# A graph layer's layer-norm stage: each partition takes seven neighbouring rows of a chunk instead of seven rows 128 apart

## The chip, the cores and the metric

The kernel runs on one core of one Trainium2 chip. The metric is the device time of one execution in microseconds (us). Before the change it is 2406.7 us, the median of three runs (2405.5 to 2409.09 us). One further execution was profiled.

## What is computed

A node table `x` of 6250 rows by 256 columns (fp32) goes through a layer norm, a relational graph convolution over 206250 edges with 16 edge types, a linear-attention branch, and a small mixture-of-experts block. Cut to what matters here:

```python
xn = _layernorm(x, axis=-1)                       # per row: (x - mean) / sqrt(var + eps)
x = x + gnn(xn, edges, edge_type, ...) + mix(xn, ...)
x = x + ffn(_layernorm(x, axis=-1), ...)

def gnn(x, edge_index, edge_type, W_rel, W_self, bias):
    xw = einsum('nd,rdh->nrh', x, W_rel)
    agg = segment_sum(xw[src, edge_type], dst)    # messages gathered by edge
    return relu(agg + x @ W_self + bias)
```

Only the first line concerns the change: the normalised rows are written once to a table in DRAM (`table`, 6272 rows, each row stored as two fp16 halves, a rounded value and what the rounding left, 1 KB in all), and everything after it reads that table.

## The kernel before

The node rows are padded to 49 tiles of 128 rows (`P` = 128, `T` = 49, `TAIL` = 106 rows in the last tile). The work falls into a prologue and a long steady part.

The prologue normalises `x` in seven chunks of seven tiles each (`CH` = 7, so 896 rows; `NC_P` = 7). A chunk is loaded by `ln_in`, which puts row `j*128 + p` of the chunk into partition `p`, slot `j`. On VectorE `ln_dve` takes the statistics of the seven slots (L762, L766), waits for the square root of ScalarE (L572), and scales (L775). ScalarE makes the rounded half (L576), GpSimd the rest (L452), and `ln_out` stores the chunk into `table` (L274). There are two chunk buffers (`buf` 0 and 1); each has its own load semaphore `x_in` and its own store semaphore `tab_out`. Loads and stores of all chunks are issued by SyncE, in the order of its program, on one queue (q1 in the profile).

Between the chunks the prologue sorts out which edges belong to which group of 64 nodes. SyncE first loads the sorted destinations as 125 rows of 1650 numbers (L253), copies three edge arrays to padded ones in DRAM (L283), and ScalarE's queue (q10) loads a shifted copy of the destinations, again as 125 rows (L587). GpSimd fetches one row per group (L456), then three windows of 2304 numbers for each of 98 groups (L465, on GpSimd's queue q0; 98 pieces of 9216 bytes for each of the three arrays). VectorE waits for these three windows after chunk 3 and before chunk 4 (L809), ScalarE before its work on them (L600).

The last chunk (chunk 6) is not full: 874 rows are left. `ln_in` loads six full tiles first (L260), then waits for `pad_made` and loads the 106 rows of the last tile (L263). `pad_made` comes from VectorE (L823): once chunk 4, the last user of buffer 0 before chunk 6, has been scaled, it sets partitions 96 to 127 of the last slot to zero. On VectorE that stands ahead of chunk 5 and chunk 6.

After the store of chunk 6, SyncE issues the loads of the relation weights (L297). GpSimd starts the steady part when all stores have landed: from then on it issues 1764 gathers (L495), each fetching 128 rows of `table` by index. TensorE sums the gathered rows with one-hot matmuls (L1271), applies the relation weights (L1285 to L1293), and the attention and expert blocks run in between. The steady part addresses `table` by row number only.

Of the kernel before, what the change touches and what calls it, by code (L numbers as in the profile page):

```python
# [14 lines left out]
P = 128  # L15
# [3 lines left out]
N = 6250  # L19
E = 206250  # L20
T = -(-N // P)
TAIL = N - (T - 1) * P
# [16 lines left out]
CH = 7  # L39
# [55 lines left out]
def build(nc, x, src, dst, etype, w_rel, w_self, g_bias, w_qkv, b_qkv, w_out, b_out, s_w1, s_b1,  # L95
# [3 lines left out]
    with ctx:  # L99
# [3 lines left out]
        def sem(name):  # L103
            return ctx.enter_context(nc.semaphore(name))


        table = nc.dram_tensor("table", (NP, 2 * D), F16).ap()
# [72 lines left out]
        def chunk(flat, width):  # L180
            return flat.rearrange("p (a b) -> p a b", b=width)

        xc = (chunk(ring_f[:, 0:CH * D], D), chunk(s_f[:, 0:CH * D], D))
# [53 lines left out]
        s = {n: sem(n) for n in names}  # L237
        x_in, tab_out, rel_in = ([s[f"{n}{buf}"] for buf in range(2)] for n in ("x_in", "tab_out", "rel_in"))
# [7 lines left out]
        NC_P = T // CH  # L246
        CHUNKS = (NC_P - NC_P // 2, NC_P // 2)
        assert NC_P == 7


        @block.sync
        def _(sp):
# [3 lines left out]
            def ln_in(n, buf):  # L256
                c = 2 * n + buf
                own = xc[buf]
                if isinstance(c, int) and c == NC_P - 1:
                    sp.dma_start(own[:, 0:CH - 1, :], x[(NC_P - 1) * CH * P:(T - 1) * P, :]  # L260
                                 .rearrange("(j p) d -> p j d", p=P)).then_inc(x_in[buf], 16)
                    sp.wait_ge(s["pad_made"], 1)
                    sp.dma_start(own[0:TAIL, CH - 1, :], x[(T - 1) * P:N, :]).then_inc(x_in[buf], 16)  # L263
                else:
                    sp.dma_start(own, x[bass.ds(c * (CH * P), CH * P), :]
                                 .rearrange("(j p) d -> p j d", p=P)).then_inc(x_in[buf], 16)

            def ln_out(n, buf, fetch=True):
                c = 2 * n + buf
                if fetch:  # L270
                    sp.wait_ge(s["xn_ready"], c + 1)
                    ln_in(n + 1, buf)
                sp.wait_ge(s["lo_ready"], c + 1)
                sp.dma_start(table[bass.ds(c * (CH * P), CH * P), :].rearrange("(j p) d -> p j d", p=P),  # L274
                             tabc[buf]).then_inc(tab_out[buf], 16)

            ln_in(0, 0)
            sp.dma_start(group_c[:, :], c_group).then_inc(s["search_in"], 16)
            sp.dma_start(ident[:, :], c_ident).then_inc(s["search_in"], 16)
            ln_in(0, 1)  # L280

            for k, (full, own) in enumerate(((dst_p, dst), (src_p, src), (typ_p, etype))):
# [6 lines left out]
            with sp.Fori(0, NC_P // 2 - 1) as k:  # L289
                ln_out(k, 0)  # L290
                ln_out(k, 1)
            def rel_load(k):

                h, r0 = k * RH // R, k * RH % R
                if k >= 2:
                    sp.wait_ge(s["rel_lo"], k - 1)
                sp.dma_start(wstage[k % 2], w_rel[r0:r0 + RH, h * P:(h + 1) * P, :].rearrange("r p c -> p r c"))\  # L297
                  .then_inc(rel_in[k % 2], 16)

            ln_out(NC_P // 2 - 1, 0)  # L300
            sp.dma_start(wq_s, w_qkv.rearrange("(h p) c -> p h c", p=P)).then_inc(s["mixing_in"], 16)
            sp.dma_start(wo_s, w_out.rearrange("(h p) c -> p h c", p=P)).then_inc(s["mixing_in"], 16)
# [442 lines left out]
        def _(dve):  # L745
# [9 lines left out]
            def ln_dve(n, buf):  # L755
                c = 2 * n + buf
                last = isinstance(n, int) and c == NC_P - 1
                dve.wait_ge(x_in[buf], (n + 1 + last) * 16)
                K = 2 * CH + 1
                base = c * K  # L760
                for j in range(CH):
                    dve.bn_stats(st[:, j, :], xc[buf][:, j, :]).then_inc(s["dve_p"], 1)  # L762
                dve.wait_ge(s["dve_p"], base + CH)
                dve.memset(carrier[:, :], 0.0)
                for j in range(CH):
                    dve.bn_aggr(mv[:, j, :], st[:, j, :]).then_inc(s["dve_p"], 1)  # L766
                dve.wait_ge(s["dve_p"], base + 2 * CH)
                dve.nop().then_inc(s["ln_done"], 1)
                dve.wait_ge(s["sd_ready"], c + 2)
                dve.reciprocal(rstd[:, :], rstd[:, :]).then_inc(s["dve_p"], 1)  # L770
                dve.wait_ge(s["dve_p"], base + 2 * CH + 1)
                if not isinstance(n, int) or n:
                    dve.wait_ge(s["lo_ready"], c - 1)
                for j in range(CH):
                    ins = dve.tensor_scalar(xnc[buf][:, j, :], xc[buf][:, j, :], mv[:, j, 0:1], rstd[:, j:j + 1],  # L775
                                            ALU.subtract, ALU.mult)
                ins.then_inc(s["xn_ready"], 1)
# [42 lines left out]
            ln_dve(2, 0)  # L820

            dve.wait_ge(s["xn_ready"], NC_P - 2)
            dve.memset(xc[0][96:P, CH - 1, :], 0.0).then_inc(s["pad_made"], 1)  # L823
            ln_dve(2, 1)
            ln_dve(NC_P // 2, 0)

# [675 lines left out]
```

## Time and profile before

| what | value |
|---|---|
| median of three runs | 2406.7 us |
| the profiled execution | 2404.67 us, of which the span of the profile is 2403.1 us |
| busy: TensorE matmul / GpSimd / VectorE / ScalarE | 82% / 73% / 52% / 28% of the span |
| prologue, up to the first gather of L495 | about 105 us |
| DMA over the whole span | 317.80 MB in 171597 packets |

A DMA is cut into packets, each one contiguous run of bytes; a packet is called a piece below. "Share of 16 engines" is the time that the packets of a queue took, summed over the core's 16 DMA engines, as a share of 16 times the stretch. A share of 6.25% is therefore one engine that is always busy; packets of one engine can overlap, so shares can go a little over 100%.

### The profile page before, as it was taken

The page shows a single profiled execution, that of the slowest core. Times are in us where ns is not written, and L with a number is a line of the kernel's source. Part 1 is how long each engine was busy: PE and PEld are TensorE (multiplying, and loading weights), DVE is VectorE, ACT ScalarE, POOL GpSimd, SP SyncE. Part 2 cuts the span into 40 slices and gives each one's busy share as a digit, 9 for nine tenths or more (in the row PEclk, how much of TensorE's full clock was granted, in tenths as well). Part 3 has the DMA queues.
Part 4 walks back from the last instruction along what each step waited for, and adds up shares of the span by engine and source line. Part 5 has one row for each costly group of instructions (what it writes and reads, how often), then busy time and mean ns, then how long its engine had stood idle before and what let it go on. Part 6 is the DMA issues. An engine that isn't in the chain of part 4 may idle for free.

```text
span 2403.1 us, 51193 instructions
## 1 busy us (share of the span) xinstructions
PE 1973.3 (82%) x17028; PEld 1598.2 (67%) x17028; DVE 1258.6 (52%) x4513; ACT 682.2 (28%) x1708; POOL 1747.4 (73%) x1836
## 2 busy tenths in 40 slices
PE   0268878878878888989998988998998988998997
PEld 0246656556656667777777777786786777777775
DVE  5755645554564555454454455465465454454452
ACT  1322222221221222233233233233232232232232
POOL 2477777777777777777777777777777777777771
PEclk9679999999999999899999999899999998998997
DMA  8654444444444444444444444444444444444441
GB/s 250 200 147 139 144 129 135 144 132 128 143 140 130 139 139 124 133 128 120 134 124 119 133 126 121 124 135 120 123 136 118 125 134 120 123 135 119 124 133 23
DMA packets 171597, 317.80 MB, mean 132 GB/s; under 512 B 38444, under 2 KB 113967, under 8 KB 171147
## 3 DMA queue, kind: packets, MB, share of 16 engines
q0 software_dynamic: 85184, 234.68, 34.8%
q1 hardware_dynamic: 84664, 81.19, 10.7%
q10 hardware_dynamic: 1638, 0.84, 0.1%
q14 instruction: 88, 0.72, 0.1%
q8 instruction: 23, 0.38, 0.1%
HBM read 284.60 MB, written 34.46 MB: 133 GB/s over the span
## 4 chain that ended last, share of the span: by engine, by line
PE 39%; POOL 30%; issue 12%; DMA 8%; DVE 8%; ACT 2%; DVEq 0%; POOLq 0%; ACTq 0%; SPq 0%
POOL ring L495 30%; PE bank L1290 11%; PE bank L1271 8%; DMA ring<-table,idx_now 5%; PE bank L1293 5%; PE bank L1285 3%; PE bank L1313 2%; DVE hot L913 2%; PE bank L1407 1%; DVE s_lo L932 1%; PE bank L1432 1%; PE bank L1421 1%; DMA work<-L_gnn_W_rel 1%; DMA wr<-typ_p,ei 1%; PE bank L1402 1%
## 5 line engine op out<-in xcount | busy, mean ns | idle before, releaser
L495 POOL DMA_INDIRECT ring<-table,idx_now x1764 | 1704.8, 966 | 531.2 <-issue 498.0
L1271 PE MATMUL bank<-hot,ring 128*128 128x192 f16 (+9 forms) x8232 | 757.7, 246 | 255.8 <-DMA ring<-table,idx_now 211.8
L1271 PEld LDWEIGHTS bank<-hot,ring 128*128 128x128 f16 x8232 | 632.2, 101 | 357.7 <-issue 153.8
L913 DVE TENSOR_SCALAR hot<-iota,key_now,hot_v 128x128 f16<-128x128 f16 (+5 forms) x1772 | 513.0, 347 | 39.0 <-PE bank L1271 17.5
L1290 PE MATMUL bank<-wr,s_hi 128*128 128x256 f16 x3136 | 371.6, 278 | 0.0
L1290 PEld LDWEIGHTS bank<-wr,s_hi 128*128 128x128 f16 x3136 | 314.3, 100 | 58.1 <-issue 9.6
L932 DVE SCALAR_TENSOR_TENSOR s_lo<-s_hi,bank 128x512 f16<-128x512 f16 x392 | 250.2, 678 | 33.7 <-ACT s_hi L629 33.4
L629 ACT ACTIVATE s_hi<-bank 128x512 f16<-128x512 f32 x392 | 211.6, 592 | 181.9 <-PE bank L1271 181.2
L1293 PE MATMUL bank<-wr,s_lo 128*128 128x256 f16 x1568 | 187.2, 273 | 0.0
L1293 PEld LDWEIGHTS bank<-wr,s_lo 128*128 128x128 f16 x1568 | 153.4, 98 | 17.7
L941 DVE SCALAR_TENSOR_TENSOR u_g<-bank,x_g 128x256 f32<-128x256 f32 x49 | 20.7, 422 | 270.4 <-PE bank L1293 260.7
L964 DVE SCALAR_TENSOR_TENSOR work<-work,bank 128x256 f16<-128x256 f16 x49 | 20.2, 412 | 259.7 <-ACT work L639 259.7
L717 ACT ACTIVATE work<-bank,b_col 128x128 f32<-128x128 f32 x49 | 18.0, 367 | 416.3 <-PE bank L1424 414.1
L639 ACT ACTIVATE work<-bank 128x256 f16<-128x256 f32 x49 | 18.8, 383 | 321.2 <-PE bank L1304 321.2
L1159 DVE TENSOR_TENSOR work<-work,bank 128x256 f32<-128x256 f32 x49 | 20.6, 421 | 166.7 <-ACT work L719 166.7
L1407 PE MATMUL bank<-work,ew 128*128 128x128 f32 x784 | 99.1, 281 | 0.0
L1407 PEld LDWEIGHTS bank<-work,ew 128*128 128x128 f32 x784 | 95.3, 199 | 0.0
L1285 PE MATMUL bank<-wown,xnt_g 128*128 128x512 f16 x294 | 92.9, 464 | 0.0
L696 ACT ACTIVATE work<-bank 128x256 f32<-128x256 f32 x49 | 18.8, 383 | 204.6 <-PE bank L1392 204.6
L692 ACT ACTIVATE stat<-stat,eps_ln 128x1 f32<-128x1 f32 x49 | 14.4, 294 | 212.8 <-DVE stat L1118 202.4
L1313 PE MATMUL bank<-wkq,work 128*128 128x512 f16 x294 | 72.0, 381 | 0.0
L709 ACT ACT_TABLE_LOAD x49 | 62.9, 1283 | 0.9
(203 smaller groups left out, 2002.9 us busy)
## 6 DMA issues: line engine op xcount, KB each, us to landing
ring<-table,idx_now POOLq DMA_INDIRECT x1764
work<-table SPq DMA_DIRECT2D x49, 128.0 KB
xnt_d<-work SPq DMA_DIRECT2D x49, 128.0 KB
xnt_g<-xnt_d SPq DMA_DIRECT2D x49, 128.0 KB
q2nt_d<-work SPq DMA_DIRECT2D x49, 128.0 KB
work<-q2nt_d SPq DMA_DIRECT2D x49, 128.0 KB
x_g<-x SPq DMA_DIRECT2D x48, 128.0 KB
u_d<-u_g SPq DMA_DIRECT2D x48, 128.0 KB
```

The costliest lines, as they stand in the source:

```text
L495: pool.indirect_dma_start(ring[:, b, :], None, own, bass.IndirectOffsetOnAxis(ap=idx_now[:, parity, b:b + 1], axis=0), oob_is_err=False)\
L629: act.activation(s_hi[:, h, :, n0:n0 + BANK_N], banks[2 * q + h][:, :].rearrange("p (n r) -> p r n", r=R), ACT.Copy, scale=1.0 / SCALE).th ...
L709: act.activation(gate[:, 4:8], gate[:, 0:4], ACT.Exp, bias=stat[:, 8:9], accum_out=stat[:, 9:10]).then_inc(s["p_exp"], 1)
L913: dve.tensor_scalar(hot[:, b % OH, 0:w], iota16[:, lo * R:hi * R], key_now[:, b:b + 1], hot_v[:, b % BLOCKS:b % BLOCKS + 1], ALU.is_equal, ...
L932: dve.scalar_tensor_tensor(s_lo[:, h, :, n0:n0 + BANK_N], s_hi[:, h, :, n0:n0 + BANK_N], -SCALE, banks[2 * q + h][:, :].rearrange("p (n r) ...
L1271: last = mm(banks[2 * q + h][:, (l - q * BANK_N) * R:(r - q * BANK_N) * R], ring[:, b, part * D + h * P:part * D + (h + 1) * P], hot[:, b ...
L1285: mm(GB[:, :], xnt_g[:, part, h, :], wown16[:, w, h, :], start=False, stop=False)
L1290: mm(GB[:, D:2 * D], s_hi[:, h, r, :], wr[:, w, h, r, :], start=False, stop=False)
L1293: last = mm(GB[:, D:2 * D], s_lo[:, h, r, :], wr[:, 2, h, r, :], start=False, stop=(h == H - 1 and r == R - 1))
L1313: last = mm(B5[:, :], xnt_m[:, part * D + h * P:part * D + (h + 1) * P], wkq16[:, w, h, :], start=False, stop=(h == H - 1 and w == 2))
L1402: last = mm(B6[:, j * P:(j + 1) * P], sw1[:, h, j * P:(j + 1) * P], xn2t[:, h * P:(h + 1) * P], start=(h == 0), stop=(h == H - 1))
L1407: last = mm(B5[:, j * P:(j + 1) * P], ew1[:, h, j, :], xn2t[:, h * P:(h + 1) * P], start=(h == 0), stop=(h == H - 1))
```

## The change

A chunk's 896 rows are dealt to the partitions in blocks: partition `p` now holds rows `7p` to `7p + 6`. Loads and stores of a chunk use the same dealing, so `table` holds what it held. For each partition the seven rows lie side by side in DRAM and in the SBUF, and one piece of 7 KB takes the place of seven of 1 KB.

The 874 rows of the last chunk now fill partitions 0 to 123 (`LAST_P` = 124) and six slots of partition 124 (`LAST_J` = 6). The rest lies in partitions 124 to 127 and not in the last slot, so the zeroing covers all seven slots of partitions 96 to 127, and the whole load of the chunk waits for it.

```diff
+        LAST_P, LAST_J = divmod(N - (NC_P - 1) * CH * P, CH)
+        assert 96 <= LAST_P < P and LAST_J
...
                 if isinstance(c, int) and c == NC_P - 1:
-                    sp.dma_start(own[:, 0:CH - 1, :], x[(NC_P - 1) * CH * P:(T - 1) * P, :]
-                                 .rearrange("(j p) d -> p j d", p=P)).then_inc(x_in[buf], 16)
                     sp.wait_ge(s["pad_made"], 1)
-                    sp.dma_start(own[0:TAIL, CH - 1, :], x[(T - 1) * P:N, :]).then_inc(x_in[buf], 16)
+                    sp.dma_start(own[0:LAST_P, :, :], x[(NC_P - 1) * CH * P:(NC_P - 1) * CH * P + LAST_P * CH, :]
+                                 .rearrange("(p j) d -> p j d", j=CH)).then_inc(x_in[buf], 16)
+                    sp.dma_start(own[LAST_P:LAST_P + 1, 0:LAST_J, :],
+                                 x[(NC_P - 1) * CH * P + LAST_P * CH:N, :].rearrange("(p j) d -> p j d", p=1))\
+                      .then_inc(x_in[buf], 16)
                 else:
                     sp.dma_start(own, x[bass.ds(c * (CH * P), CH * P), :]
-                                 .rearrange("(j p) d -> p j d", p=P)).then_inc(x_in[buf], 16)
+                                 .rearrange("(p j) d -> p j d", p=P)).then_inc(x_in[buf], 16)
...
-                sp.dma_start(table[bass.ds(c * (CH * P), CH * P), :].rearrange("(j p) d -> p j d", p=P),
+                sp.dma_start(table[bass.ds(c * (CH * P), CH * P), :].rearrange("(p j) d -> p j d", p=P),
                              tabc[buf]).then_inc(tab_out[buf], 16)
...
             dve.wait_ge(s["xn_ready"], NC_P - 2)
-            dve.memset(xc[0][96:P, CH - 1, :], 0.0).then_inc(s["pad_made"], 1)
+            dve.memset(xc[0][96:P, :, :], 0.0).then_inc(s["pad_made"], 1)
```

The order of instructions changes in one place only. On SyncE, around the load of the last chunk, the program before reads (each row is one DMA with its destination, source and shape; `ring` is the memory of buffer 0):

```order
27 L260 DMA ring<-x 128x6x256 [waits xn_ready]
28 L263 DMA ring<-x 106x256 [waits pad_made]
29 L274 DMA table<-ring 128x7x512 [waits lo_ready]
30 L301 DMA work<-L_mix_W_qkv 128x2x768
31 L302 DMA work<-L_mix_W_out 128x2x256
```

and the changed program reads:

```order
27 L264 DMA ring<-x 124x1792 [waits pad_made,xn_ready]
28 L266 DMA ring<-x 1x1536
29 L279 DMA table<-ring 128x3584 [waits lo_ready]
30 L306 DMA work<-L_mix_W_qkv 128x2x768
31 L307 DMA work<-L_mix_W_out 128x2x256
```

The wait for `pad_made` has moved ahead of the large load, which now has 124 rows of 1792 numbers. The stores and the other loads stand where they stood.

On VectorE, between the scaling of chunk 4 and the statistics of chunk 5, the changed program reads (`ring` again buffer 0, `s_hi` buffer 1):

```order
50 L780 TENSOR_SCALAR ring<-ring,mv,rstd 128x256 x6
51 L828 MEMSET ring 32x1792 [waits xn_ready]
52 L767 BN_STATS st<-s_hi 128x6 [waits x_in1]
53 L767 BN_STATS st<-s_hi 128x6 x6
54 L769 MEMSET carrier 128x1 [waits dve_p]
```

Nothing moved here; row 51 was a memset of 32x256 before.

## Rows read from the trace of the kernel before

**Rows 1.** The page: the chain that ended last by engine, and the costliest group.

```profile
PE 39%; POOL 30%; issue 12%; DMA 8%; DVE 8%; ACT 2%; DVEq 0%; POOLq 0%; ACTq 0%; SPq 0%
...
L495 POOL DMA_INDIRECT ring<-table,idx_now x1764 | 1704.8, 966 | 531.2 <-issue 498.0
```

**Rows 2.** Waits of GpSimd: what for, us in total, times, longest.

```profile
POOL ring L495 <- PE bank L1271: 18.4, 62, 0.3
```

**Rows 3.** The chain that ended last, 0 to 200 us: start, us, what.

```profile
1.44 13.67 DMA ring<-x
...
39.46 19.80 DMA wr<-typ_p,ei
...
94.47 6.26 DMA work<-L_gnn_W_rel
```

**Rows 4.** Timeline 0 to 130 us: start, us, engine, line, operation, idle before.

```profile
47.43 8.69 SPq L274 DMA_DIRECT2D table<-ring  x1
...
62.23 4.52 POOL L452 TENSOR_TENSOR work<-s_lo,work 128x1792 f16<-128x1792 f32 x1 [14.97 <-ACT work L576]
...
63.22 3.56 DVE L813 TENSOR_TENSOR gate<-wr,group_c 98x18 f32<-98x18 f32 x1
...
66.82 0.18 DVE L815 TENSOR_TENSOR gate<-wr,group_c 98x18 f32<-98x18 f32 x1
...
73.49 0.37 SPq L260 DMA_DIRECT2D ring<-x  x1
...
73.58 0.27 DVE L823 MEMSET ring<- 32x256 f32 x1
...
73.92 0.39 SPq L263 DMA_DIRECT2D ring<-x  x1
...
80.85 2.38 DVE L762 BATCH_NORM_STATS2 st<-ring 128x6 f32<-128x256 f32 x7
...
82.57 3.40 ACT L606 ACTIVATE idx_t<-bank 128x392 int32<-128x392 f32 x5
...
83.36 0.48 DVE L766 BATCH_NORM_AGGREGATE mv<-st 128x2 f32<-128x6 f32 x6
...
85.75 0.27 ACT L572 ACTIVATE rstd<-mv,eps_ln 128x7 f32<-128x7 f32 x1
...
94.05 0.38 SPq L274 DMA_DIRECT2D table<-ring  x1
...
104.70 0.21 POOL L479 COPY idx_now<-idx_t 128x36 int32<-128x36 int32 x1 [10.68 <-issue]
```

**Rows 5.** DMA queues from 36.5 to 39.5 us: packets, MB, share of 16 engines.

```profile
q1 hardware_dynamic: 634, 0.64, 60.2%
q10 hardware_dynamic: 60, 0.38, 31.2%
```

**Rows 6.** The same from 42 to 48 us.

```profile
q0 software_dynamic: 152, 1.15, 92.0%
q10 hardware_dynamic: 22, 0.13, 9.0%
q1 hardware_dynamic: 27, 0.03, 2.6%
```

**Rows 7.** The same from 78.4 to 79.8 us.

```profile
q1 hardware_dynamic: 61, 0.06, 13.5%
```

**Rows 8.** The same from 9 to 10.5 us.

```profile
q1 hardware_dynamic: 142, 0.31, 71.5%
```

**Rows 9.** The same from 69 to 70.5 us.

```profile
q1 hardware_dynamic: 510, 0.52, 103.1%
```

**Rows 10.** DMA from 73 to 78 us: GB/s in 40 slices of 0.125 us.

```profile
GB/s 0 0 0 0 0 0 0 0 0 0 0 0 90 180 57 164 49 16 25 8 74 147 279 377 393 385 393 393 377 385 385 393 385 377 361 336 230 82 49 41
```

**Rows 11.** Timeline of VectorE around 145 us: another memset.

```profile
145.24 0.48 DVE L887 MEMSET work<- 128x512 f32 x1 [0.17 <-DVE bias_part L885]
```

**Rows 12.** Waits 0 to 140 us: what for, us in total, times, longest.

```profile
ACT work L576 <- DMA table<-work: 15.3, 1, 15.3
```

## The prediction, as it was written before the changed kernel ran

> **What bounds the kernel now.** I read the page first, then GpSimd's waits, then the chain of waits of the first 200 us, then the timeline of the prologue, and last the DMA queues in short windows.
>
> The page shows that GpSimd's 1764 gathers take 0.97 us each with 0.28 us of issue between two [rows 1]; 1764 times 1.25 is 2203 us of 2403. In all these gathers GpSimd waited for TensorE only 18.4 us, never longer than 0.3 at once [rows 2]. So the steady part is an unbroken row of gathers that does not care how `table` was written; the change can only move the moment at which that row begins. The first index copy stands at 104.70 [rows 4], and each us by which it moves is a us at the end. The whole question lies in the prologue.
>
> The prologue's chain runs through the first chunk's load (13.67 us), the fetch of the edge windows (19.80 us, landing at 59.3), then VectorE's chunks 4, 5 and 6, the store of chunk 6 at 94.05 and the weight loads issued behind it [rows 3, 4]. GpSimd's start and the weights hang on that one store.
>
> **The change part by part.** All shifts are of the store at 94.05, made against the profiled execution's 2404.67 us (span 2403.1 and 1.6 around it), which lies 2.0 us under the median 2406.7; the shift is then added to the median.
>
> *The bytes themselves.* A quiet stretch of 1 KB pieces has 510 in 1.5 us at 103.1%, so 16 x 1.5 x 1.031 / 510 = 0.0485 us a piece [rows 9]. The 6.6 KB pieces on q10 took 16 x 3 x 0.312 / 57.6 = 0.26 us (0.38 MB over 6600 bytes gives the 57.6), or 25.4 bytes per ns [rows 5]. Seven KB are then 0.28 us against 7 x 0.0485 = 0.34. A chunk is 56 small or 8 large pieces on each engine, 2.7 against 2.25 us: 0.4 us less for each transfer. Only two transfers stand on the chain. In the first chunk's load those 0.4 us are bounded by the 125-row load queued ahead of it on five engines and by its neighbours, -2 to +1; I take 0. The last store gives -0.4.
>
> *The edge windows (39.46 to 59.3).* Here the queues meet. From 42 to 48 us q0 has 1.15 MB, about 125 pieces, in 16 x 6 x 0.92 = 88 engine-us: 0.71 us each, 13.0 bytes per ns, half the rate of rows 5 [rows 6]. In the same six us q10 and q1 moved 22 and 27 pieces, nearly the same number, though their sizes differ more than six times [rows 6]: where queues meet on an engine, it seems to take one piece of each in turn. Then a 1 KB piece, 0.05 us, becomes a 7 KB piece, 0.28 us, at every turn. The 294 pieces of the three windows are 18 on each engine, and q1 has a store, a load and another store waiting, 24 pieces on each engine, so nearly every turn pays: 18 x 0.23 = +4.1 us. Upwards, if large pieces run at half rate too, 18 x (0.55 - 0.05) = +9. Downwards, the store of chunk 1 held ScalarE for 15.3 us [rows 12] and SyncE stuck for 8.69 us in issuing one store [rows 4]; if eight pieces an engine clear this jam, a dozen pieces of the window may run at full rate, 12 x (0.71 - 0.36) = -4. I take +4, the row of rows 6 with its equal counts being the nearest.
>
> *A stall that goes.* VectorE's little L813 took 3.56 us, its twin L815 0.18; it ran beside GpSimd's L452 of chunk 3, from 62.23 to 66.75 [rows 4]. That L452 was late only because ScalarE waited 15.3 us for the store of chunk 1. Of eight pieces an engine, that store should be done by about 50, L452 before the windows land, and L813 alone: -3.4. If the store stays late, 0.
>
> *The zeroing.* 0.27 us for 256 columns and 0.48 for 512 [rows 4, 11], so 0.27 + 6 x 0.21 = 1.55 us for 1792. VectorE's chunk 5 and the whole last load stand behind it: +1.3, contained in the next term.
>
> *The last chunk's load.* Before, it was issued at 73.49, ahead of the zeroing, and was used at 80.85 with no wait [rows 4]. How many engines carry it now? The 125-row load on q10 keeps 31.2% of 16 engines busy, which is 5 [rows 5]; the 106-row tail keeps 13.5%, which is 2 [rows 7]; 128-row transfers fill all 16 [rows 9]. 5 and 2 are the largest divisors of 125 and 106 up to 16. For 124 that is 4: 31 pieces one after the other on each of four engines, with twelve idle.
> [...]
> A piece of 7168 bytes costs 0.28 us at the rate of rows 5, so 31 are 8.7 us; at the half rate of rows 6 it is 0.55 and 17.1 us. Between these, the stretch from 9 to 10.5 us, in which a 125-row load was most of the traffic, moved 0.31 MB in 17.2 engine-us, 18.1 bytes per ns [rows 8]: 0.40 us a piece, 12.3 us. I take 12.3, as it is the same kind of load with little beside it. From the memset's start: 1.55 for it, 0.1 to the issue, 2.0 until data flow (issued at 73.49, flowing fully from 75.9, first bytes at 74.5 [rows 4, 10]), 12.3, 0.1 to land: 16.0 us. Before, the statistics began 80.85 - 73.58 = 7.3 us after the memset. So +8.7; with 8.7 us of load +5.1, with 17.1 us +13.5.
>
> *A wait that goes.* In chunk 6 ScalarE's square root began at 85.75 although VectorE was ready at 83.84, because five index copies were in its way [rows 4]. With the chunk later, they are done: -1.9. Were they still in the way, 0.
>
> Sum: 0 + 4 - 3.4 + 8.7 - 1.9 - 0.4 = +7.0. In this execution 2411.7; on the median 2413.7 us.
>
> **The rivals.**
>
> *Four engines at full rate, and windows hardly later.* For it: q10's pieces ran at 25.4 bytes per ns beside a store [rows 5], and nothing else runs during the last load. Against it: rows 8. With +1 for the windows: 1 - 3.4 + 5.1 - 1.9 - 0.4 = +0.4, 2407 us, no change that can be told: the measurement tells about 0.2%, 4.8 us.
>
> [...]
> [...]
>
> *The load uses all 16 engines and is hidden*, so the change does what it says. Then only the zeroing stays: 4 - 3.4 + 1.3 - 0.4 = +1.5, 2408 us. Against it: rows 5 and 7.
>
> *Faster.* Again 16 engines, and the jam on q1 clears so that the windows land 4 us earlier; this decides from the point at which the windows land before 58 us. -4 - 3.4 + 1.3 - 0.4 = -6.5, 2400 us. For it: the 8.69 us that SyncE stuck and the 15.3 us of ScalarE. Against it: equal counts in rows 6, and the divisors.
>
> **How the numbers follow.** The forecast gets 0.30, full rate 0.27, hindrance 0.25, 16 engines hidden 0.10, faster 0.08. The forecast's own range is 2409 to 2418 (windows 0 to +6, load 11 to 15 us). Slower by over 0.2% needs +4.8: three quarters of the forecast (0.23), nearly all of hindrance (0.24), little of the others (0.06): 0.53. Faster: 0.06 of its case and 0.02 of full rate with windows early: 0.08. The rest, 0.39, is within 0.2%. The range of 8 in 10 reaches from 2403 (full rate, windows 3 us early) to 2420 (hindrance with windows at +6).
>
> **What would show it.** In the new profile: the 124-row load at about 25% of 16 engines for 8 to 17 us, VectorE idle before chunk 6's statistics and the load named as releaser; L813 at 0.2 us; the edge windows landing at about 63; the memset at 1.55 us; the index copy of GpSimd at about 112. I am wrong if the last load fills 16 engines, if the windows land before 58, or if the time moves by more than the first index copy does, since then something in the steady part changed.

## The result, and the profile after

The medians of seven runs each are 2409.09 us before and 2417.63 us after. The ratio is 1.0032, with a 95% interval from 1.0021 to 1.0044. The changed kernel is slower by 8.5 us; the interval reaches from 5 to 10.6 us. The forecast was 2413.7 us, which is 7.0 us above the median before that was known then. In the profiled execution of the changed kernel the span is 2418.2 us and the time 2419.77 us.

Lines have moved down by 5. The costliest group of the page is still the row of gathers, as in [rows 1]:

```profile
L500 POOL DMA_INDIRECT ring<-table,idx_now x1764 | 1712.3, 971 | 530.9 <-issue 499.2
```

So the place to look is again the moment at which this row begins. Two steps of the chain of waits in the prologue (columns: start, us, what) answer to [rows 3]; the second is new, since before the last chunk's load was not waited for:

```profile
39.75 21.65 DMA wr<-typ_p,ei
...
74.60 14.84 DMA ring<-x
```

The timeline of the changed kernel in the prologue (start, us, engine, line, operation, idle time before) answers to [rows 4]:

```profile
47.71 0.35 SPq L279 DMA_DIRECT2D table<-ring  x1
...
51.44 3.57 POOL L457 TENSOR_TENSOR work<-s_lo,work 128x1792 f16<-128x1792 f32 x1 [3.90 <-ACT work L581]
...
61.43 1.42 DVE L814 TENSOR_SCALAR wr<-wr,group_c 98x2304 f32<-98x2304 int32 x1 [11.80 <-DMA wr<-typ_p,ei]
...
65.36 0.18 DVE L818 TENSOR_TENSOR gate<-wr,group_c 98x18 f32<-98x18 f32 x1
...
72.64 1.55 DVE L828 MEMSET ring<- 32x1792 f32 x1 [0.43 <-DVE ring L780]
...
74.27 0.28 SPq L264 DMA_DIRECT2D ring<-x  x1
...
78.03 0.44 SPq L306 DMA_DIRECT2D work<-L_mix_W_qkv  x1
...
89.46 2.39 DVE L767 BATCH_NORM_STATS2 st<-ring 128x6 f32<-128x256 f32 x7 [9.23 <-DMA ring<-x]
...
92.55 0.30 ACT L577 ACTIVATE rstd<-mv,eps_ln 128x7 f32<-128x7 f32 x1 [7.29 <-DVEq L773]
...
100.88 0.36 SPq L279 DMA_DIRECT2D table<-ring  x1
...
111.25 0.21 POOL L484 COPY idx_now<-idx_t 128x36 int32<-128x36 int32 x1 [10.39 <-issue]
```

Read it from below. GpSimd's first index copy stands at 111.25 and not at 104.70: +6.55. The last store stands at 100.88 and not at 94.05: +6.83. The statistics of chunk 6 begin at 89.46 and not at 80.85, and VectorE has waited 9.23 us for the load of `ring`, where before it did not wait. Up to that point the prologue is not late: the zeroing starts at 72.64, 0.94 us *earlier* than before, because the edge windows land 2.1 us later (61.43 against 59.29) while the small comparison (L818, L813 before) takes 0.18 us and not 3.56. It is alone now: GpSimd's piece of chunk 3 runs from 51.44 to 55.0 and not beside it, since ScalarE does not wait 15.3 us for the store of chunk 1. SyncE too is no longer stuck in the issue of a store (0.35 us at 47.71 against 8.69); e7 and e11 below show that this is not what held ScalarE.

That the last load runs on few engines is seen in the DMA queues of the changed kernel from 76 to 78 us (packets, MB, share of 16 engines), before other transfers come in:

```profile
q1 hardware_dynamic: 25, 0.18, 26.9%
```

Four engines that are always busy are 25%. The same query from 84 to 88 us, with the weight loads that were issued from 78.03 on beside it:

```profile
q1 hardware_dynamic: 502, 0.85, 108.4%
```

All 16 engines are full there, with 0.85 MB in 4 us: 213 GB/s.

### The profile page after: what moved, and what is told of

Its sections match the earlier page's. It is cut to its first block, busy times and chain, and to the rows that moved or that the text cites. A ratio compares the mean times of both kernels' runs of the same rounds, so it can differ in the third digit from the quotient of the medians.

```text
span 2418.2 us, 51194 instructions
## 1 busy us (share of the span) xinstructions
PE 1981.8 (82%) x17028; PEld 1608.1 (66%) x17028; DVE 1252.5 (52%) x4513; ACT 683.1 (28%) x1708; POOL 1754.2 (73%) x1836
## 3 DMA queue, kind: packets, MB, share of 16 engines
q1 hardware_dynamic: 73918, 81.19, 10.5%
## 4 chain that ended last, share of the span: by engine, by line
PE 38%; POOL 32%; issue 13%; DMA 8%; DVE 7%; ACT 1%; DVEq 0%; POOLq 0%; ACTq 0%; SPq 0%
POOL ring L500 32%; PE bank L1295 10%; PE bank L1276 8%; DMA ring<-table,idx_now 6%; PE bank L1298 5%; PE bank L1290 3%; PE bank L1318 2%; PE bank L1412 2%; DVE hot L918 2%; DMA ring<-x 1%; PE bank L1407 1%; DVE s_lo L937 1%; PE bank L1437 1%; DMA wr<-typ_p,ei 1%; PE bank L1426 1%
## 5 line engine op out<-in xcount | busy, mean ns | idle before, releaser
L946 DVE SCALAR_TENSOR_TENSOR u_g<-bank,x_g 128x256 f32<-128x256 f32 x49 | 20.6, 421 | 259.4 <-PE bank L1298 259.4
L1164 DVE TENSOR_TENSOR work<-work,bank 128x256 f32<-128x256 f32 x49 | 20.6, 421 | 166.8 <-ACT work L724 166.8
L1412 PEld LDWEIGHTS bank<-work,ew 128*128 128x128 f32 x784 | 100.4, 207 | 0.0
```

The lines of the kernel that those rows point to most:

```text
L1412: last = mm(B5[:, j * P:(j + 1) * P], ew1[:, h, j, :], xn2t[:, h * P:(h + 1) * P], start=(h == 0), stop=(h == H - 1))
```

## The experiments

Twelve runs were made, of eleven kernels (e12 repeats e8). Times are compared with the kernel before on the same chip in the same hour, whose median was 2404.4 us in the first group of four, 2404.4 in the second, 2403.8 in the third and 2404.45 in one run beside the last. Starts of instructions are compared with [rows 4].

**The last load on 16 engines** (e1). The 124 rows are cut so that 112 rows can go to 16 engines (16 times 7):

```diff
-                    sp.dma_start(own[0:LAST_P, :, :], ...)
+                    for p0, p1 in ((0, 112), (112, LAST_P)):
+                        sp.dma_start(own[p0:p1, :, :], ...)
...
-                dve.wait_ge(x_in[buf], (n + 1 + last) * 16)
+                dve.wait_ge(x_in[buf], (n + 1 + 2 * last) * 16)
```

> The changed kernel, but the 124-row load of the last chunk is two DMAs, of 112 rows (a multiple of 16) and 12 rows; zeroing, order and all pieces of 7 KB stay. Theory (the four engines that carry 124 rows are the loss): the load takes 2 to 3 us of flow and lands by about 79, VectorE's wait before chunk 6's statistics (9.2 us in the changed kernel) falls under 0.5 us, but the square root is again behind the index copies (back +1.9); the store of chunk 6 goes from 100.88 to about 93.6, the first index copy from 111.25 to about 104.3, the time to that of the kernel before within 2 us. Rival 1 (the wide zeroing and the order are the loss): the store stays at 99 or later, the time at +8. Rival 2 (the steady part got slower by itself, since the gathers ran from 105.5 to 2351.0 before and from 112.0 to 2365.0 after, 7.5 us longer): the store moves as in the theory, but the gathers still take 2253 us from first to last and the time stays +6 or more.

Measured: 2405.04 us, ratio to before 1.0004 (0.9995 to 1.0013). The whole loss is gone. Its timeline:

```profile
74.79 0.78 SPq L265 DMA_DIRECT2D ring<-x  x2
...
80.67 2.38 DVE L768 BATCH_NORM_STATS2 st<-ring 128x6 f32<-128x256 f32 x7
...
85.57 0.26 ACT L578 ACTIVATE rstd<-mv,eps_ln 128x7 f32<-128x7 f32 x1
...
93.86 0.36 SPq L280 DMA_DIRECT2D table<-ring  x1
...
104.19 0.21 POOL L485 COPY idx_now<-idx_t 128x36 int32<-128x36 int32 x1 [10.36 <-issue]
```

The load is issued half a microsecond later than in the changed kernel, and still VectorE waits for nothing at 80.67: its work on chunk 5 covers the load. The square root stands 4.90 us behind the statistics again, as before (85.75 against 80.85), where it stands 3.09 behind them in the changed kernel. The DMA queues from 76 to 78 us show what changed:

```profile
q1 hardware_dynamic: 76, 0.54, 80.2%
```

Three times the bytes in the same stretch, 80.2% against 26.9%. From 76.75 to 78 us alone the share is 103.6%: all 16 engines carry the load.

**The last chunk in the old dealing** (e2). Chunks 0 to 5 keep the change; chunk 6 is loaded, zeroed and stored as before:

```diff
-                    sp.wait_ge(s["pad_made"], 1)
-                    sp.dma_start(own[0:LAST_P, :, :], ...)
-                    sp.dma_start(own[LAST_P:LAST_P + 1, 0:LAST_J, :], ...)
+                    sp.dma_start(own[:, 0:CH - 1, :], ...)
+                    sp.wait_ge(s["pad_made"], 1)
+                    sp.dma_start(own[0:TAIL, CH - 1, :], ...)
...
-            dve.memset(xc[0][96:P, :, :], 0.0)
+            dve.memset(xc[0][96:P, CH - 1, :], 0.0)
```

> The changed kernel with the last chunk as it was before (1 KB pieces, six tiles loaded ahead of the zeroing, then 106 rows, only one slot zeroed); chunks 0 to 5 keep their 7 KB pieces. Theory: the load lands about 79.3, the store of chunk 6 at about 92.5 (1.6 us earlier than the 94.05 of before: edge windows +2.1, L813's stall -3.4, the rest small), the first index copy near 103, the time 1 to 2 us under that of before, too little to tell. Rival 1 (the 7 KB pieces in chunks 0 to 5 cost time): store at 95 or later. Rival 2 (steady part): gathers still 2253 us.

Measured: 2404.64 us, ratio 0.9996 (0.9987 to 1.0005). Its timeline:

```profile
61.88 1.42 DVE L813 TENSOR_SCALAR wr<-wr,group_c 98x2304 f32<-98x2304 int32 x1 [12.28 <-DMA wr<-typ_p,ei]
...
80.05 2.37 DVE L766 BATCH_NORM_STATS2 st<-ring 128x6 f32<-128x256 f32 x7
...
93.25 0.38 SPq L278 DMA_DIRECT2D table<-ring  x1
...
103.91 0.21 POOL L483 COPY idx_now<-idx_t 128x36 int32<-128x36 int32 x1 [10.69 <-issue]
```

So six chunks in blocks cost nothing that can be told, and the loss is in the seventh. The first index copy is 0.8 us earlier than before, and 0.9 us later than I expected; about half of that is that the windows are late by 2.6 here and not by 2.1.

**The zeroing alone** (e3). The kernel before, with the wide zeroing and with the whole last load behind it, but in the old dealing, on all engines (90.1% from 76 to 78 us):

```diff
+                    sp.wait_ge(s["pad_made"], 1)
                     sp.dma_start(own[:, 0:CH - 1, :], x[(NC_P - 1) * CH * P:(T - 1) * P, :]
                                  .rearrange("(j p) d -> p j d", p=P)).then_inc(x_in[buf], 16)
-                    sp.wait_ge(s["pad_made"], 1)
...
-            dve.memset(xc[0][96:P, CH - 1, :], 0.0)
+            dve.memset(xc[0][96:P, :, :], 0.0)
```

> The kernel before with only the zeroing widened to seven slots and the load of the last chunk put behind it; all pieces 1 KB. Theory: the six-tile load is issued 1.8 us later and is now on the path: chunk 6's statistics at about 82.4 in place of 80.85, the square root still behind the index copies, the store at about 95.5 in place of 94.05 (+1.4). Rival 1 (zeroing and order are the loss): the store at 99 or later.

Measured: 2400.07 us in its one run. Its timeline:

```profile
57.93 1.42 DVE L809 TENSOR_SCALAR wr<-wr,group_c 98x2304 f32<-98x2304 int32 x1 [8.52 <-DMA wr<-typ_p,ei]
...
72.54 1.55 DVE L823 MEMSET ring<- 32x1792 f32 x1 [0.43 <-DVE ring L775]
...
81.33 2.39 DVE L762 BATCH_NORM_STATS2 st<-ring 128x6 f32<-128x256 f32 x7 [1.20 <-DMA ring<-x]
...
93.24 0.38 SPq L274 DMA_DIRECT2D table<-ring  x1
```

The windows landed 1.36 us earlier in this run, for no reason of the edit, so the distance to them is what counts: the last store is 93.24 - 57.93 = 35.31 us behind the landing, against 94.05 - 59.29 = 34.76 before. The zeroing and the later load cost 0.55 us in that distance, less than the 1.4 expected. They are not the cause.

**The weight loads out of the way** (e4). The changed kernel, with the three weight loads, which SyncE issues after the last load, put behind the scaling of chunk 6. The last load then has no other loads beside it, only stores:

```diff
             ln_out(NC_P // 2 - 1, 0)
-            sp.dma_start(wq_s, ...)
-            sp.dma_start(wo_s, ...)
-            sp.dma_start(wown[:, :, D:2 * D], ...)
             ln_out(NC_P // 2 - 1, 1, fetch=False)
+            sp.wait_ge(s["xn_ready"], NC_P)
+            sp.dma_start(wq_s, ...)
+            sp.dma_start(wo_s, ...)
+            sp.dma_start(wown[:, :, D:2 * D], ...)
             ln_out(NC_P // 2, 0, fetch=False)
```

> The changed kernel with the three weight loads that stand behind the last chunk's load (L306 to L308) moved behind the scaling of chunk 6, so that the last load has the DMA engines almost to itself. If the four engines slow down because other loads run beside them (in the changed kernel the last load met these three from 81 us on): the load lands at about 84.5 in place of 89.4, 31 pieces at 0.28 us, and VectorE's wait falls from 9.2 to about 4.3 us. If the four engines hinder each other: it still lands at 88 or later. The total time says little here, since the three loads then stand ahead of the last store.

Measured: 2409.08 us in one run. Its timeline:

```profile
74.82 0.28 SPq L264 DMA_DIRECT2D ring<-x  x1
...
88.76 2.38 DVE L768 BATCH_NORM_STATS2 st<-ring 128x6 f32<-128x256 f32 x7 [7.99 <-DMA ring<-x]
```

and its DMA queues from 81.5 to 84 us, with nothing beside the four engines:

```profile
q1 hardware_dynamic: 31, 0.22, 24.8%
```

The wait for the load falls from 9.23 to 7.99 us: the weight loads cost 1.2 us of it. Most of the wait stays. In the quiet stretch a piece of 7 KB takes 16 x 2.5 x 0.248 / 31 = 0.32 us on the mean of the four engines. Over the whole load, whose pieces flow from about 75.8 to 88.2, it is 12.4 / 31 = 0.40. That is the pace of the slowest engine, and it includes first pieces that took 0.6 to 1.5 us. The four do not end together. Behind the pieces of a load stand packets of under 512 bytes, of 0.009 us each, and by their number I take them for one from each engine that carried the load: 16 of them stand behind the six-tile load of the kernel before (77.3 to 77.8 us), 2 behind its 106 rows (79.7 to 80.1). I call them closing packets. Here the first such packets after 82 us stand at 85.6, and the last ahead of the statistics at 88.2. Four streams do not all run at the 0.28 that the rate of [rows 5] gives, and they do not all run at half of it either.

**Two engines** (e5), a larger dose of the same cause: 122 rows, whose largest divisor up to 16 is 2, then the other two rows.

```diff
-                    sp.dma_start(own[0:LAST_P, :, :], ...)
+                    for p0, p1 in ((0, 122), (122, LAST_P)):
+                        sp.dma_start(own[p0:p1, :, :], ...)
```

> The changed kernel with the last chunk's load cut into 122 + 2 (+ 1) rows instead of 124 (+ 1). If a load of r rows goes to the largest divisor of r up to 16 in engines (2 for 122), 62 pieces stand one after the other on each of two engines. Theory (the number of engines decides, and engines that carry such a load slow each other in part): with a piece between 0.28 us (alone) and 0.43 us (the 13.3 us of 31 pieces in the changed kernel's profile) the load takes 17 to 27 us instead of 13.3; fewer partners, so I expect 0.33 us and 20.5 us. The share in the first quiet stretch is 12.5% of 16 engines instead of 25%; the statistics of chunk 6 begin near 97 instead of 89.5, the last store near 108 instead of 100.9, the time is 7 us above the changed kernel's, 15 above the kernel before (ratio 1.006). Rival (the size of the pieces or the place of the load behind the zeroing costs the time, not the engines): nothing moves against the changed kernel, statistics at 89.5, ratio 1.003.

Measured: 2418.59 us, ratio 1.0063 (1.0046 to 1.0080). Its timeline:

```profile
73.95 0.69 SPq L265 DMA_DIRECT2D ring<-x  x2
...
95.67 2.38 DVE L768 BATCH_NORM_STATS2 st<-ring 128x6 f32<-128x256 f32 x7 [15.75 <-DMA ring<-x]
...
107.09 0.36 SPq L280 DMA_DIRECT2D table<-ring  x1
```

and its DMA queues from 76.5 to 78 us, which show two engines (12.5%):

```profile
q1 hardware_dynamic: 10, 0.07, 11.8%
```

From the issue to the statistics it takes 21.72 us; less the 1.54 that e4 has outside its load (13.94 - 12.4), that is 20.2 us for 62 pieces, 0.33 us a piece, as expected. In the stretch shown, before the weight loads, it is 16 x 1.5 x 0.118 / 10 = 0.28. The wait is 15.75 us where four engines had 9.23 and sixteen none.

**92 rows and 32 rows** (e6). As e4, with the load cut into 92 and 32 rows. 92 rows still go to four engines (24.7% of 16 below), 92 / 4 = 23 pieces on each. The 32 rows go to all sixteen, two pieces on each: 12 closing packets from 76.3 to 77 us match the other twelve engines. The four then have 25 pieces each, where in e4 they have 31.

```diff
+                    for p0, p1 in ((0, 92), (92, LAST_P)):
+                        sp.dma_start(own[p0:p1, :, :], ...)
```

> As e4_weights_later (nothing else is moved during the last load), but the load is cut into 92 rows and 32 rows (and 1). [...] In e4 the slowest engine took 0.40 us a piece, most pieces 0.27 to 0.28 and about a quarter twice that. [...]

Measured: 2408.22 us in one run. Its timeline:

```profile
74.15 0.66 SPq L265 DMA_DIRECT2D ring<-x  x2
...
84.15 2.38 DVE L769 BATCH_NORM_STATS2 st<-ring 128x6 f32<-128x256 f32 x7 [4.04 <-DMA ring<-x]
```

From the issue at 74.15, with the 1.54 us that e4 has outside its load, 25 pieces would put the statistics at 82.7 with 0.28 us each and at 85.7 with the 0.40 of e4. They stand between, at 84.15: (10.0 - 1.54) / 25 = 0.34 us a piece. This mean does not decide between the two, since it includes the first pieces, which were slow here too (0.5 to 1.2 us each for those that began from 75.04 to 75.86). The DMA queues from 77 to 78.2 us, with nothing beside the four engines, say more:

```profile
q1 hardware_dynamic: 17, 0.12, 24.7%
```

That is 16 x 1.2 x 0.247 / 17 = 0.28 us a piece, where e4 has 0.32, and the closing packets of the four engines stand together, from 82.37 to 82.48, where in e4 they lie between 85.6 and 88.2. So four engines did not slow each other in this stretch, as they seem to in e4. With one run of each that is as far as it goes, and why the two differ is not shown. 25 pieces on an engine instead of 31, each of them quicker, take 3.9 us off the load.

**Which large pieces delay the edge windows** (e7 and e8): e2 with only the loads, or only the stores, of chunks 0 to 5 in blocks. In both, `table` holds the rows of a chunk in another order than the gathers expect, so they serve for times alone.

```diff
 # e7: stores of all chunks as before
-                sp.dma_start(table[...].rearrange("(p j) d -> p j d", p=P), tabc[buf])
+                sp.dma_start(table[...].rearrange("(j p) d -> p j d", p=P), tabc[buf])
 # e8: loads of all chunks as before
-                    sp.dma_start(own, x[...].rearrange("(p j) d -> p j d", p=P))
+                    sp.dma_start(own, x[...].rearrange("(j p) d -> p j d", p=P))
```

> As e2_last_chunk_old (the last chunk in the old dealing), but all stores go in the old dealing too, 896 pieces of 1 KB; only the loads of chunks 0 to 5 have 7 KB pieces. The table then holds the rows of a chunk in another order. The edge windows took 18.4 and 19.8 us where all pieces were of 1 KB, and 21.7 to 22.3 us where all were of 7 KB. During them the store of chunk 1 ends and a load, a store, a load and a store follow. If each kind of large piece takes its turn at its own length, half of the 2.9 us stays: 20.6 us. If only the stores count, 19; if only the loads, 22. The issue of the store of chunk 2 should hold SyncE for several us again (8.7 in the kernel before), ScalarE should wait again for the store of chunk 1 (15.3 us there) and the small comparison beside GpSimd should again take 3.6 us if GpSimd is as late.

> As e2_last_chunk_old, but all loads go in the old dealing, 896 pieces of 1 KB; only the stores of chunks 0 to 5 have 7 KB pieces. The table then holds the rows of a chunk in another order. Edge windows: 20.6 us if both kinds of large piece cost their length at each turn, 22 if only the stores count, 19 if only the loads. ScalarE's wait of 15.3 us for the store of chunk 1 and the 3.6 us of the small comparison should be gone if it is the pieces of the stores that made them.

Measured: 2407.35 and 2400.82 us, one run each. The chain of waits of e7 and its waits (what for, us in total, times, longest):

```profile
40.04 18.40 DMA wr<-typ_p,ei
```

```profile
ACT work L580 <- DMA table<-work: 11.8, 1, 11.8
```

and the chain of e8, in whose waits there is no such row:

```profile
39.11 18.80 DMA wr<-typ_p,ei
```

My 20.6 us missed in both runs: with one kind of large piece alone the windows were as quick as before. What I expected of ScalarE holds: small pieces in the stores bring its wait back, large ones take it away. What I expected of SyncE in e7 did not come: the issue of the store of chunk 2 took 0.40 us, so ScalarE's wait does not come from that hold. GpSimd was not as late as before either (59.35 and not 62.23). The small comparison took 0.17 us, but the instruction ahead of it, beside which GpSimd now ran, took 5.82 us in place of 2.56:

```profile
59.92 5.82 DVE L814 SCALAR_TENSOR_TENSOR wr<-wr 98x2304 f32<-98x2304 f32 x1
```

The stall had moved, and cost 3.3 us again. In e8 the last store stood at 89.31 and the first index copy at 100.00, the earliest so far. That pointed to a version that might be faster than both kernels.

**Chunks 0 to 3 in blocks, chunks 4 to 6 as before** (e9). While the windows are fetched, the stores of chunks 1 to 3 then have 7 KB pieces and the loads of chunks 4 and 5 have 1 KB pieces, as in e8, and the table is in order. Control e10 is the kernel before with the loop written out; e11 is the reverse of e9, with blocks in chunks 4 and 5 alone; e12 is e8 again.

```diff
-                                 .rearrange("(j p) d -> p j d", p=P)).then_inc(x_in[buf], 16)
+                                 .rearrange("(p j) d -> p j d" if c < 4 else "(j p) d -> p j d", p=P)).then_inc(x_in[buf], 16)
...
-                sp.dma_start(table[...].rearrange("(j p) d -> p j d", p=P),
+                deal = "(j p) d -> p j d" if c >= 4 else "(p j) d -> p j d"
+                sp.dma_start(table[...].rearrange(deal, p=P),
...
-            with sp.Fori(0, NC_P // 2 - 1) as k:
+            for k in range(NC_P // 2 - 1):
```

> The kernel before with the new dealing in chunks 0 to 3 alone (SyncE's loop over chunks 0 to 3 is written out, since the shape of a transfer now hangs on the chunk). While the edge windows are fetched, the loads (chunks 4 and 5) then have 1 KB pieces and the stores (chunks 1 to 3) 7 KB pieces, as in e8_stores_only, but the table is in its proper order. Theory from e7 and e8 (windows are as quick as before as long as one of the two kinds has small pieces; large pieces of the stores clear the queue, so ScalarE does not wait for the store of chunk 1 and the small comparison does not stand beside GpSimd): windows 18.8 us and landing near 58, comparison 0.18 us instead of 3.56, last store near 90 (89.3 in e8, 94.05 before), first index copy near 100.5; time 4 us under the kernel before, ratio 0.9983. Rival (e8's early windows were the scatter of one run): windows 20 to 22 us, last store 93 to 94, ratio 1.000.

> The kernel before with SyncE's loop over chunks 0 to 3 written out and nothing else. It is there to say what of e9_first_four_chunks comes from that. No theory expects anything of it: last store 93 to 94.5, windows 18.4 to 19.8 us, the comparison 3.6 us, ratio 1.000.

> The reverse of e9_first_four_chunks: the new dealing in chunks 4 and 5 alone, so that during the edge windows the loads have 7 KB pieces and the stores 1 KB pieces, as in e7_loads_only. If one kind of large piece alone does not delay the windows: 18.4 us as in e7 and landing near 58; ScalarE waits 10 to 15 us for the store of chunk 1, and a stretched instruction of VectorE beside GpSimd costs about 3 us again; last store near 93. If loads of 7 KB delay the windows: 20.5 us or more, last store near 95.

> e8_stores_only once more, without a change. In seven profiles with 7 KB stores the edge windows took 21.7 to 22.3 us or landed at 61.1 to 62.0; in e8 alone they took 18.8 and landed at 57.9, although e9_first_four_chunks, with the same pieces during the windows, took 22.05. If the small pieces of the loads of chunks 0 to 3 (the only other difference) decide: 18.8 us again. If e8 was a scatter of one run and stores of 7 KB delay the windows whatever the loads are: 21.5 to 22.3 us, landing at 60.6 to 61.5, last store near 92.5.

Measured: e9 2402.47 us, ratio 0.9989 (0.9980 to 0.9998); e10 2402.85 us, ratio 0.9998 (0.9989 to 1.0007); e11 2398.34 and e12 2402.80 us in one run each. The edge windows in the chain of waits of e9:

```profile
39.79 22.05 DMA wr<-typ_p,ei
```

In that of e10:

```profile
39.43 17.98 DMA wr<-typ_p,ei
```

In that of e11:

```profile
39.59 18.40 DMA wr<-typ_p,ei
```

In that of e12:

```profile
39.59 19.70 DMA wr<-typ_p,ei
```

And the end of e9's prologue in its timeline:

```profile
65.80 0.18 DVE L817 TENSOR_TENSOR gate<-wr,group_c 98x18 f32<-98x18 f32 x1
...
93.23 0.38 SPq L278 DMA_DIRECT2D table<-ring  x1
...
103.92 0.21 POOL L483 COPY idx_now<-idx_t 128x36 int32<-128x36 int32 x1 [10.72 <-issue]
```

e9 did what the theory expects of the comparison (0.18 us), but its windows took 22.05 us, which is the rival's mark, and its last store came 0.8 us earlier and not 4. It is faster than the kernel before by about 2.6 us with an interval that just leaves out 1; that is less than the 0.2% that this measurement was said to tell, its interval overlaps that of e10, and its profile accounts for 0.8 us. Against the profile of e10, whose first index copy stands at 102.85, it is 1.1 us later. I do not count it as a gain. Its ScalarE also waited 5.9 us for the store of chunk 1, which the theory did not expect. e10 does the work of the kernel before, yet its windows landed 1.85 us and its last store stood 1.86 us earlier (57.44 and 92.19): so far do two profiles of the same work differ. e12 fell between its two marks: 19.70 us, landing at 59.31 as in the kernel before, and its last store at 90.67 is then 3.4 us earlier, which is the 3.56 - 0.18 of the comparison. So e8's early windows were partly scatter, and what large stores with small loads bring in all three profiles (e8, e9, e12) is that the stall goes. e11 has small stores again; its ScalarE waited 13.9 us and its comparison (L817) took 3.56, although its store of chunk 2 was issued in 0.38 us.

## Why the prediction was right, and where its sizes were not

*The moment at which the gathers begin decides.* Right. The first index copy moved by 6.55 us (forecast about 7, at 112), and the time by 8.5 us with an interval that holds 6.55. In the one profiled execution the span grew by 15.1; the rest lies in the gathers, whose mean went from 966 to 971 ns though nothing of their code had changed. That this is scatter is shown by kernels with the same steady part. The gathers of e11, by line:

```profile
L499 POOL DMA_INDIRECT ring<-table,idx_now x1764 | 1701.6, 965 | 531.2 <-issue 498.4 <-PE bank L1275 17.9 <-DMA ring<-table,idx_now 14.3
```

The gathers of e9:

```profile
L499 POOL DMA_INDIRECT ring<-table,idx_now x1764 | 1714.5, 972 | 530.9 <-issue 498.3 <-PE bank L1275 17.4 <-DMA ring<-table,idx_now 14.6
```

13 us lie between these two, and e9's profiled execution took 2414.57 us where the median of its kernel is 2402.47. One profile says where a wait is, not what 0.3% is made of.

*The last load on four engines.* Right in kind, and the whole cause: with sixteen engines the loss is gone (e1), with two it doubles in ratio (1.0063 against 1.0032). In the seven sizes read from q1 and q10, the number of engines is the largest divisor up to 16 of the number of rows: 125 (31.2%, five, [rows 5]), 106 (13.5%, two, [rows 7]), 128 (103.1%, sixteen, [rows 9]), 112 (103.6%, sixteen, e1), 124 (24.8 to 26.9%, four, e4 and the changed kernel), 122 (11.8%, two, e5) and 92 (24.7%, four, e6).

*The size of that load.* The term that was mis-sized on the long side of the sum. From the start of the zeroing to the statistics I took 16.0 us; it was 89.46 - 72.64 = 16.82. Before it was 80.85 - 73.58 = 7.27, so the term is +9.55 and not +8.7. I wrote that nothing else runs during the last load. That was wrong: SyncE issues the weight loads from 78.03 on, they fill the engines (the 108.4% above), and without them (e4) the same stretch is 88.76 - 73.19 = 15.57, or +8.3. The price of 12.3 us for the load, taken from [rows 8], was that of four engines alone (12.4 in e4). That was luck: of the 142 packets of [rows 8], 112 were under 2 KB, so it was not the same kind of load.

*Hindrance, and full rate.* Neither happened. At full rate, 0.28 us a piece, the wait would have been about 4 us shorter; e4 has four engines with no other load beside them, and its slowest needs 0.40 us a piece. The case called hindrance, 0.25 of the chances, puts the load at half rate: 0.55 us a piece, 17.1 us, 2418.5 us in all. e4 took 12.4. That four engines on one load slow each other to half rate was an estimate of mine, and no run shows it. The quiet stretches of e4 and e6 give 0.32 and 0.28 us a piece. So four engines can run at the full rate, and where they did not, the loss was much smaller than half. Why it was there in e4 and not in e6, on one run of each, and which partitions each engine wrote, stays open.

*The edge windows.* +4 forecast, +2.14 measured in these two profiles (61.43 against 59.29). Much of that miss is likely scatter: the windows landed at 57.44, 57.93 and 59.29 in the three profiles with small pieces alone (e10, e3, before), and from 61.11 to 61.97 in the six with large stores and large loads in chunks 0 to 5 (the changed kernel, e1, e2, e4, e5, e6); between the means, 58.2 and 61.6, lie 3.4 us. The reason that I gave fares worse. It says that each large piece of q1 costs the windows' queue its length. In the stretch of [rows 6], from 42 to 48 us, the changed kernel has:

```profile
q0 software_dynamic: 152, 1.15, 84.2%
q1 hardware_dynamic: 27, 0.18, 12.2%
```

q1 moved as many packets as before, nearly all of 7 KB now, and q0 moved the same 1.15 MB: no turn was paid for there. From 46 to 50 us it is otherwise. In the kernel before the queues had:

```profile
q0 software_dynamic: 107, 0.74, 84.8%
q1 hardware_dynamic: 77, 0.08, 9.9%
```

And in the changed kernel:

```profile
q0 software_dynamic: 73, 0.55, 67.1%
q1 hardware_dynamic: 44, 0.28, 32.7%
```

With fewer pieces q1 takes three times the share, and the windows' queue moves a quarter less. e7 and e8 show once more that my sum, which counts each large piece by itself, is not the law of it: either kind alone cost nothing that stands out of the scatter. The windows took 17.98 to 19.80 us in the five profiles with small stores (before, e3, e7, e10, e11), 18.80 and 19.70 with small loads (e8, e12), 21.65 to 22.25 where both were large (the changed kernel, e1, e2), and 22.05 in e9. Why e9 belongs to the last group is open.

*The stall of the comparison.* Right: 0.18 for 3.56 us, and by the way that was forecast (ScalarE's wait, then GpSimd's piece of chunk 3 earlier). The runs add that it is the stores' pieces that decide: ScalarE waited 11.8 us (e7) and 13.9 us (e11) with small stores, 5.9 us in e9 and not at all in e8 and e12 with large ones. SyncE's hold of 8.69 us is another matter: it was gone in e7 and e11 too, where ScalarE still waited.

*The zeroing.* 1.55 us, as forecast (0.27 + 6 x 0.21 is 1.53); by itself 0.55 us of the path (e3).

*The wait of the square root.* Forecast -1.9: from the statistics to the square root 4.90 us before, 3.09 after, -1.81. e1 has 4.90 again, so it goes because the chunk is late, as said.

*The last store.* Forecast -0.4; from its issue to the index copy 10.65 before, 10.37 after, -0.28.

The terms as measured are +2.14 - 3.38 + 9.55 - 1.81 - 0.28 = +6.22, and 0.33 between that I had no term for (0.31 of it between chunk 4's statistics and the zeroing, 6.13 us before and 6.44 after). The sum of 7.0 owes its closeness to the 6.55 of these two profiles to errors that partly cancel: windows 1.9 too high, load 0.85 and the unnamed 0.33 too low. An estimate with the mean landings of the windows, 3.4 us apart, and with what follows the landing in these two profiles (the index copy 45.41 us later before, 49.82 after), is +7.8, nearer to the 8.5 of the medians; the profile of the kernel before landed late.

## What to carry to other kernels

Before cutting a transfer into fewer, larger pieces, look at the number of rows it is cut into: here 124 rows put 0.9 MB on four engines, and cutting off 12 rows put it back on sixteen. In the changed kernel ScalarE's wait for the store of chunk 1 (15.3 us) went and GpSimd's piece of chunk 3 began at 51.44 and not at 62.23, but where large loads came with large stores the windows that another queue was fetching landed 3.4 us later on the mean (61.6 against 58.2); here the two effects cancelled (e2, ratio 0.9996). A row with a reason ("nothing runs beside it") deserves a look at what is issued in that stretch, even where the code next to it has not changed.

## What the runs showed of the hardware that was not expected

Four engines with 31 pieces of 7 KB each took 0.32 us a piece in a quiet stretch, and the slowest 0.40 over the whole load (e4); with 23 pieces each they took 0.28 in a quiet stretch (e6). Two engines took 0.28 before the weight loads came and 0.33 over the whole load (e5). With four engines on one load and all sixteen on others, the core moved 213 GB/s with every engine busy, while 1 KB pieces alone give 0.52 MB in 1.5 us, 347 GB/s [rows 9].

One store of 896 pieces of 1 KB held SyncE for 8.69 us in its issue while the windows were fetched [rows 4]; the same bytes in 128 pieces of 7 KB took 0.35 us to issue at the same place. So did (0.40 and 0.38 us) a store of 896 pieces behind a load of 7 KB pieces (e7, e11), but there the issue of the next load held SyncE, for 3.70 and 6.17 us.
